# Causal convolution of a gated block: Toeplitz windows from a pre-split kernel in DRAM, and the low part of the rows shared between two engines

**Profiler page.** How to read it: one execution, slowest core, us unless ns; L and a number is a source line. 1 busy time by engine, 2 the same in 40 slices (tenths; PEclk the granted TensorE clock), 3 DMA queues, 4 the chain that set the end, 5 groups by cost and what they waited for, 6 DMA issues and landing times. The chain is left out here.

```text
span 675.6 us, 8496 instructions; the slowest of 8 cores (670.5 to 675.6 us)
## 1 busy us (share of the span) xinstructions
PE 567.0 (84%) x3222; PEld 376.6 (56%) x3222; DVE 589.5 (87%) x840; ACT 303.2 (45%) x358; POOL 265.0 (39%) x159
## 2 busy tenths in 40 slices
PE   1873999999999899996889998988978489879875
PEld 1541777777777677774457633443444245546552
DVE  1798899999999999997896279999999998999942
ACT  2663332223322332221434222244555379999950
POOL 0477567656666666630020000055656700200200
PEclk9797899999999999998999999998979769998978
DMA  7733201111111011101101500000001000000000
GB/s 210 226 111 91 81 32 45 33 32 32 31 47 32 32 32 47 32 1 15 63 1 33 155 0 0 1 0 1 0 1 63 1 0 2 2 1 3 1 17 16
DMA packets 14540, 25.73 MB, mean 38 GB/s; under 512 B 2466, under 2 KB 2850, under 8 KB 14500
## 3 DMA queue, kind: packets, MB, share of 16 engines
q1 hardware_dynamic: 14500, 25.19, 13.0%
HBM read 24.66 MB, written 0.52 MB: 37 GB/s over the span
## 5 line engine op out<-in xcount | busy, mean ns | idle before, releaser
L541 PE MATMUL psum<-sb_kv_high,sb_toeplitz_high 128*128 128x512 f32 x320 | 128.8, 402 | 24.9 <-DVE sb_kv_low L554 24.3
L821 PE MATMUL psum<-sb_region_d,sb_work 128*128 128x512 f32 x256 | 126.7, 625 | 6.4 <-DVE sb_work L1113 4.5
L541 PE MATMUL psum<-sb_kv_high,sb_toeplitz_low 128*128 128x512 f32 x320 | 126.0, 394 | 0.0
L541 PE MATMUL psum<-sb_kv_low,sb_toeplitz_high 128*128 128x512 f32 x320 | 125.8, 393 | 0.0
L467 POOL TENSOR_TENSOR sb_region_c<-sb_region_a,sb_region_b 128x2048 f32<-128x2048 f32 x31 | 116.6, 3760 | 0.0
L554 DVE TENSOR_TENSOR sb_kv_low<-sb_region_c,sb_kv_high 128x2048 fp32r<-128x2048 f32 (+1 forms) x35 | 102.7, 2934 | 2.0 <-ACT sb_kv_high L500 1.9
L494 ACT CAST sb_toeplitz_high<-sb_toeplitz 128x512 fp32r<-128x512 f32 x32 | 19.8, 620 | 160.8 <-PE psum L541 154.5
L541 PEld LDWEIGHTS psum<-sb_kv_high,sb_toeplitz_high 128*128 128x128 f32 x320 | 60.8, 190 | 49.7 <-issue 27.2
L1611 DVE TENSOR_SCALAR_CACHE_REDUCE sb_work<-psum,sb_small 128x1024 f32<-128x1024 f32 x64 | 79.6, 1276 | 1.2 <-ACT sb_region_b L1867 0.6
L589 DVE TENSOR_TENSOR sb_region_c<-psum,sb_region_b 128x2048 f32<-128x2048 f32 x31 | 71.0, 2292 | 3.2
L514 POOL TENSOR_TENSOR sb_toeplitz_low<-sb_toeplitz,sb_toeplitz_high 128x512 fp32r<-128x512 f32 x32 | 42.0, 1312 | 81.2 <-ACT sb_toeplitz_high L494 81.2
(11 more groups left out here) (224 smaller groups left out, 869.9 us busy)
## 6 DMA issues: line engine op xcount, KB each, us to landing
sb_toeplitz<-k_toeplitz SPq DMA_DIRECT2D x32, 256.0 KB, 2.6
sb_x<-x SPq DMA_DIRECT2D x4, 1024.0 KB, 12.2
sb_region_c<-ctx SPq DMA_DIRECT2D x16, 256.0 KB, 5.9
sb_region_d<-L_xattn_Wkv SPq DMA_DIRECT2D x1, 2048.0 KB, 10.3
sb_keys<-L_ffn_weight SPq DMA_DIRECT2D x1, 1024.0 KB, 9.5
sb_x<-L_ffn_expert_w SPq DMA_DIRECT2D x1, 1024.0 KB
sb_x<-L_xattn_Wq SPq DMA_DIRECT2D x1, 1024.0 KB
sb_region_b<-L_xattn_Wp SPq DMA_DIRECT2D x1, 1024.0 KB, 6.3
```

The source lines that it names most:

```text
L541: last = nc.tensor.matmul(m.psum[:, NC * u + lc, :], weights[:, u, block_of], rows[:, u, chunk], start=(mc == 0 and n == 0), stop=(mc == l ...
L821: last = nc.tensor.matmul(out[:, u, :], m.ctx_stage[:, u, c * P:(c + 1) * P], m.w_kv[:, c, column:column + D], start=(c == 0), stop=(c == ...
```

**Starting point.**

- runs of the kernel: 693.31, 680.54, 710.65 us
- profiled execution: time, span of the slowest core: 677.4 us, 675.6 us
- spans of the eight cores: 670.5 to 675.6 us
- VectorE, TensorE, GpSimd busy over the span: 589.5 us (87%), 567.0 us (84%), 265.0 us (39%)
- load block, convolution block: 0 to 59.9 us, 59.9 to about 316 us
- first and last gate of a whole group (L589): start at 76.65 and 305.91 us
- Toeplitz split: ScalarE L494, GpSimd L514, mean of one: 620 ns, 1312 ns
- sync engine issues the first of the small loads (L263): at 13.46 us

**Computes.**

```python
def _L0_xattn_ref(v, k, bias, x1, x2, num_heads):      # v = layernorm(x); x1 = x2 = ctx; num_heads = 8
    B, D, L = v.shape                                  # 8, 256, 512
    H = D // num_heads                                 # 32 groups
    vr, x1r, x2r = (t.reshape(B, H, num_heads, L) for t in (v, x1, x2))
    kv = vr[:, :, :, None, :] * x2r[:, :, None, :, :]  # 64 products of rows per group and batch
    y = irfft(rfft(kv, 2 * L) * rfft(k, 2 * L))[..., :L]   # causal convolution along L, one filter per group
    y = y + kv * skip
    return einsum('bhijl,bhil->bhjl', y, x1r)
x = x + tanh(g_xattn[0]) * _L0_xattn_ref(layernorm(x), k, fside_S2_0, ctx_2048, ctx_2048, 8)
# then: expert layer with a router, cross attention with fake-quantised q, k, v and weights, ternary linear layer
```

**Change tried.** The host no longer prepares the 32 windows of 128x512. It passes the 32 filters reversed and padded, as 32 rows of 640. The load block brings these rows in ahead of the small loads, ScalarE rounds them (between tiles 0 and 1), VectorE subtracts (after tile 2), and the two parts are stored to DRAM. In the convolution each group loads two windows, high and low, straight from there: 128 overlapping rows of 512, each one element further on, into three buffers. The windows come out with the output features reversed within each 128, so the gate reads a turned copy of the context, loaded group by group (128 KB), and the transpose back uses a reversed identity. ScalarE and GpSimd no longer split the filter. GpSimd takes the last 256 of the 2048 columns of kv_low (the last 512 in group 0), with a semaphore of its own; VectorE does the other 1792.

```diff
@@ load_and_transpose
+            sp.dma_start(m.k_rows, io["k_reversed"]).then_inc(k_loaded, 16)
             for dst, src in smalls:
                 sp.dma_start(dst, src).then_inc(small_loaded, 16)
             for t in range(C_BUFFERS, NT):
...
                 load_c(t)
-            for u in range(2):
-                sp.dma_start(m.toeplitz[:, u, :], io["k_toeplitz"][u]).then_inc(m.toeplitz_loaded[u], 16)
+                if t == C_BUFFERS:
+                    sp.wait_ge(k_low_ready, 1)
+                    for part, rows in enumerate(m.k_parts_of_rows):
+                        sp.dma_start(io["k_parts"][part], rows.bitcast(F32)).then_inc(k_stored, 16)
+            sp.wait_ge(k_stored, 32)
+            for g in range(T_BUFFERS):
+                load_windows(sp, m, io, g)
+            for g in range(2):
+                load_turned_ctx(sp, m, io, g)
...
                     if t >= 2:
                         skip_gate(t - 2)
+                    if t == 2:
+                        dve.wait_ge(k_high_ready, 1)
+                        nc.vector.tensor_tensor(m.k_parts_of_rows[1], m.k_rows, m.k_parts_of_rows[0].bitcast(F32), ALU.subtract).then_inc(k_low_ready, 1)
...
             for t in range(NT):
+                if t == 1:
+                    act.wait_ge(k_loaded, 16)
+                    nc.scalar.copy(m.k_parts_of_rows[0], m.k_rows).then_inc(k_high_ready, 1)
                 if t + 2 < NT:
                     normalise(t + 2)
@@ new functions (ROW = 640, T_BUFFERS = 3)
+def window(rows, part, g):
+    return bass.AP(tensor=rows.tensor, offset=(part * NG + g) * ROW, ap=[[1, P], [1, D]])
+def load_windows(sp, m, io, g):
+    u = g % T_BUFFERS
+    for part in range(2):
+        sp.dma_start(m.windows[part][:, u, :].bitcast(F32), window(io["k_parts"], part, g)).then_inc(m.windows_loaded[u][part], 16)
+def load_turned_ctx(sp, m, io, g):
+    sp.dma_start(m.turned_ctx[:, g % 2, :], io["ctx_turned"][g]).then_inc(m.turned_ctx_loaded[g % 2], 16)
@@ convolve (SHARE = NC * WIDE - 256)
             for g in range(2, NG):
-                sp.wait_ge(toeplitz_low, g - 1)
-                sp.dma_start(m.toeplitz[:, g % 2, :], io["k_toeplitz"][g]).then_inc(toeplitz_loaded[g % 2], 16)
+                sp.wait_ge(gated, g - 1)
+                load_turned_ctx(sp, m, io, g)
+                if g + 1 < NG:
+                    sp.wait_ge(conv_done, g - 1)
+                    load_windows(sp, m, io, g + 1)
...
-                nc.scalar.copy(m.toeplitz_high[:, u, :], m.toeplitz[:, u, :]).then_inc(toeplitz_high, 1)
...
                 if g >= 2:
-                    pool.wait_ge(kv_low, g - 2 + NC)
+                    pool.wait_ge(kv_low, g - 2 + NC - 1)
+                    pool.wait_ge(kv_low_last, g - 1)
                 products(nc.gpsimd, g, 0, NC).then_inc(products_ready, 1)
-            def split_toeplitz(g):
+            def split_last(g):
                 u = g % 2
-                pool.wait_ge(toeplitz_high, g + 1)
-                nc.gpsimd.tensor_tensor(m.toeplitz_low[:, u, :], m.toeplitz[:, u, :], m.toeplitz_high[:, u, :].bitcast(F32),
-                                        ALU.subtract).then_inc(toeplitz_low, 1)
-            split_toeplitz(0)
+                chunk = slice((NC - 1) * WIDE if g == 0 else SHARE, NC * WIDE)
+                pool.wait_ge(kv_high, ready(g))
+                nc.gpsimd.tensor_tensor(m.kv_low[:, u, chunk], m.kv[:, u, chunk], m.kv_high[:, u, chunk].bitcast(F32),
+                                        ALU.subtract).then_inc(kv_low_last, 1)
             form(1)
-            split_toeplitz(1)
-            for g in range(2, NG):
-                form(g)
-                split_toeplitz(g)
+            for g in range(NG):
+                split_last(g)
+                if g + 2 < NG:
+                    form(g + 2)
...
-                chunk = slice(lo * WIDE, hi * WIDE)
+                chunk = slice(lo * WIDE, hi * WIDE if g == 0 else SHARE)
...
-                nc.vector.tensor_tensor(four(m.z), four(y), c[:, :, g, :].unsqueeze(2).to_broadcast([P, CB, GW, GW]),
+                nc.vector.tensor_tensor(four(m.z), four(y), turned(g).unsqueeze(2).to_broadcast([P, CB, GW, GW]),
```

More of the change, by code:

```diff
@@ L25 @@
 GW = 8
+ROW = 640
 NG = SEQ // GW
@@ L32 @@
 C_BUFFERS = 8
+T_BUFFERS = 3
 LN_EPS = 1e-5
@@ L72, in allocate @@
     m.ternary = sb("ternary", [P, NC, D], BF16)
+    m.reversal = m.ternary[:, 0, 0:2 * P].bitcast(F32)
     m.ternary_scale = sb("ternary_scale", [P, 1])
@@ L106, in allocate @@
     m.w_kv_loaded = ctx.enter_context(nc.semaphore("w_kv_loaded"))
-    m.toeplitz_loaded = [ctx.enter_context(nc.semaphore(f"toeplitz_loaded{u}")) for u in range(2)]
+    m.windows_loaded = [[ctx.enter_context(nc.semaphore(f"windows_{part}_loaded{u}")) for part in ("high", "low")] for u in range(T_BUFFERS)]
+    m.turned_ctx_loaded = [ctx.enter_context(nc.semaphore(f"turned_ctx_loaded{u}")) for u in range(2)]
     m.experts_loaded = ctx.enter_context(nc.semaphore("experts_loaded"))
@@ L126, in allocate @@
     m.w_kv = d.rearrange("p (c n) -> p c n", c=NC)
+    m.k_rows, *m.k_parts_of_rows = (d[0:NG, i * ROW:(i + 1) * ROW] for i in range(3))
+    m.k_parts_of_rows = [t.bitcast(F32R) for t in m.k_parts_of_rows]
     m.n_int = b[:, 0:2048].bitcast(I16).rearrange("p (u n) -> p u n", u=2)
@@ L143, in allocate, with allocate_windows @@
     return m
+def window(rows, part, g):
+    return bass.AP(tensor=rows.tensor, offset=(part * NG + g) * ROW, ap=[[1, P], [1, D]])
+def allocate_windows(nc, m, ctx):
+    m.windows = [ctx.enter_context(nc.sbuf_tensor(f"sb_windows_{name}", [P, T_BUFFERS, D], F32R)) for name in ("high", "low")]
+    m.turned_ctx = ctx.enter_context(nc.sbuf_tensor("sb_turned_ctx", [P, 2, CB * GW], F32))
+def load_windows(sp, m, io, g):
[4 more added lines that the diff above has]
+    sp.dma_start(m.turned_ctx[:, g % 2, :], io["ctx_turned"][g]).then_inc(m.turned_ctx_loaded[g % 2], 16)
 def allocate_parts(nc, m, ctx):
@@ L149, in allocate_parts @@
                            for name in ("high", "low"))
-    m.toeplitz_high, m.toeplitz_low = (ctx.enter_context(nc.sbuf_tensor(f"sb_toeplitz_{name}", [P, 2, D], F32R))
-                                       for name in ("high", "low"))
 def allocate_later(nc, m, ctx):
@@ L200, in load_and_transpose @@
     small_loaded = sem("small_loaded")
+    k_loaded = sem("k_loaded")
+    k_high_ready = sem("k_high_ready")
+    k_low_ready = sem("k_low_ready")
+    k_stored = sem("k_parts_stored")
     stats_done = sem("stats_done")
@@ L227, in load_and_transpose @@
         (m.bits[:], io["bits"].partition_broadcast(P)),
+        (m.reversal, io["reversal"]),
         (m.router_w[:], io["L0_ffn_router_w"].rearrange("(c p) n -> p c n", p=P)),
@@ L436, in convolve @@
 def convolve(nc, m, io, sem):
-    toeplitz_loaded = m.toeplitz_loaded
-    toeplitz_high = sem("toeplitz_high")
-    toeplitz_low = sem("toeplitz_low")
     first_products = sem("first_products")
@@ L449, in convolve @@
     kv_low = sem("kv_low")
+    kv_low_last = sem("kv_low_last")
     conv_done = sem("conv_done")
@@ L455, in convolve @@
     WIDE = CHUNK * GW * GW
+    SHARE = NC * WIDE - 256
     def four(t):
@@ L488, in _ @@
                 u = g % 2
-                act.wait_ge(toeplitz_loaded[u], 16 * (g // 2 + 1))
                 if g >= 2:
                     act.wait_ge(conv_done, g - 1)
-                nc.scalar.copy(m.toeplitz_high[:, u, :], m.toeplitz[:, u, :]).then_inc(toeplitz_high, 1)
                 for lo, hi in parts(g):
@@ L526, in _ @@
             for g in range(NG):
-                u = g % 2
-                pe.wait_ge(toeplitz_low, g + 1)
+                u, w = g % 2, g % T_BUFFERS
+                for loaded in m.windows_loaded[w]:
+                    pe.wait_ge(loaded, 16 * (g // T_BUFFERS + 1))
                 if g >= 2:
@@ L533, in _ @@
                 for lc in range(NC):
-                    if g == 0 or lc == 0:
-                        pe.wait_ge(kv_low, lc + 1 if g == 0 else g + NC)
+                    if lc == NC - 1:
+                        pe.wait_ge(kv_low_last, g + 1)
+                    elif g == 0 or lc == 0:
+                        pe.wait_ge(kv_low, lc + 1 if g == 0 else g + NC - 1)
                     for mc in range(lc + 1):
-                        block_of = slice((lc - mc) * P, (lc - mc + 1) * P)
+                        block_of = slice((NC - 1 - lc + mc) * P, (NC - lc + mc) * P)
                         chunk = slice(mc * WIDE, (mc + 1) * WIDE)
-                        passes = ((m.toeplitz_high, m.kv_high), (m.toeplitz_high, m.kv_low), (m.toeplitz_low, m.kv_high))
+                        high, low = (t[:, w, block_of] for t in m.windows)
+                        passes = ((high, m.kv_high), (high, m.kv_low), (low, m.kv_high))
                         for n, (weights, rows) in enumerate(passes):
-                            last = nc.tensor.matmul(m.psum[:, NC * u + lc, :], weights[:, u, block_of], rows[:, u, chunk],
```

(23 more changed lines are left out.)

**Effect.** The edit saved 3.2% of the run time.

The changed kernel took 657.5 us (median; 656.7 to 659.2), and its ratio to the kernel before is 0.9676, with a 95% interval of 0.9656 to 0.9696: 3.2% faster, about 22 us. The profiled execution took 659.2 us, its slowest core 657.4 us.

What follows compares the result with a forecast made beforehand. VectorE was taken to limit the convolution: 18 us saved there, less 3 us for the load block and 1 us for the opening, net 14 us off about 679 us, giving 665 us, range 653 to 679.

Steps and rivals of the forecast that it cites:

- The mechanism: Convolution: VectorE limits; GpSimd's products, freed from the Toeplitz chain, start after VectorE's split and stretch neither mix nor gate.
- TensorE's floor: Convolution: the shortest group TensorE's matmuls allow, put at about 6.9 us, close to VectorE's forecast group.
- The group's length: Convolution: VectorE's group falls from 7.6 to about 7.0 us, 30 x 0.6 = 18 us saved.
- the smaller split: VectorE's split in each convolution group: shortened to 1792 columns, about 2.0 us when alone.
- The share itself: GpSimd's 256 columns in the convolution: about 0.5 us, overlapping the split's beginning, charged with 0.4 us.
- The load block: Before the convolution: ScalarE waits for the filter rows before tile 3; 3 us charged against the gain.
- The stall of ScalarE on the filter rows: Load block: a stall of 7 us, some of which ScalarE would have spent waiting for GpSimd anyway.
- The opening: Start of the convolution: GpSimd's first products meet VectorE's at once, charged with 1 us.
- The slower side: Convolution windows land too late to be hidden: at 10 us a group about 750 us; chance of slower 0.05.

**Why the prediction was right, and which terms were off.**

**The main cause.** The kernel became 22 us faster chiefly because GpSimd's products moved away from VectorE's split. In the kernel before, GpSimd formed the products of the next group only after it had split the filter, and that had to wait for the end of a convolution; so the products (3.7 us) began ahead of VectorE's split and held it up, to 3.07 us in the mean (90 to 285 us) where it takes 2.28 alone. VectorE, busy 98.6% of the time, set the pace at 7.6 us a group. The chain in the kernel before, each with the wait ahead of it:

```profile
198.05 0.62 ACT L494 CAST sb_toeplitz_high<-sb_toeplitz 128x512 fp32r<-128x512 f32 x1 [5.71 <-PE psum L541]
198.75 1.30 POOL L514 TENSOR_TENSOR sb_toeplitz_low<-sb_toeplitz,sb_toeplitz_high 128x512 fp32r<-128x512 f32 x1 [3.14 <-ACT sb_toeplitz_high L494]
200.01 3.72 POOL L467 TENSOR_TENSOR sb_region_c<-sb_region_a,sb_region_b 128x2048 f32<-128x2048 f32 x1
```

VectorE's split in the kernel before, in the kernel before with GpSimd's order alone changed, and in the changed kernel (count, us in total, mean ns):

```profile
L554 DVE TENSOR_TENSOR sb_kv_low<-sb_region_c,sb_kv_high 128x2048 fp32r<-128x2048 f32 x26 | 79.9, 3073 | 0.0
L554 DVE TENSOR_TENSOR sb_kv_low<-sb_region_c,sb_kv_high 128x2048 fp32r<-128x2048 f32 x26 | 64.8, 2492 | 0.0
L610 DVE TENSOR_TENSOR sb_kv_low<-sb_region_c,sb_kv_high 128x1792 fp32r<-128x1792 f32 x29 | 65.5, 2260 | 0.0
```

Taken over 30 groups, an estimate from these means, the split's own time accounts for nearly all of the gain: 30 x (3.07 - 2.26) = 24.3 of the 24.6 us between first and last gate, and with GpSimd's order alone 30 x (3.07 - 2.49) = 17.4 of 17.9 us. With nothing changed but that order (products ahead of the filter's split) the kernel before took 0.9724 of its time (0.9641 to 0.9808), where the whole change took 0.9676 (0.9656 to 0.9696).

**The mechanism was forecast.** The prediction named VectorE as the limit in the convolution, said that products freed from the filter's chain would start right after the split and run under the mix and the gate without slowing them, and that TensorE's floor would come next. The trace after shows all of it: products start within 0.1 us of a split's end, mix and gate keep 2.27 and 2.29 us, and TensorE's matmuls follow each other without a gap.

**The group's length was set too high.** The forecast was about 7.0 us a group, 18 us saved; measured are 6.8 us and 24.6 us saved. From start to start, VectorE's gate, split and mix take 2.21 + 2.23 + 2.37 = 6.8 us: the split was charged with 2.4 us (2.0 alone and 0.4 for the overlap with GpSimd's share) and starts only 2.23 us ahead of the mix. TensorE's floor is 6.8, not 6.9 us: with no gap left, 30 matmuls follow each other in that time.

**What the smaller split was to bring fell away.** The prediction counted the shorter split (1792 instead of 2048 columns, about 2.0 us alone) as part of VectorE's relief. Alone, 1792 columns do take 2.02 us (measured in the changed kernel with GpSimd's share put ahead of its products), but beside GpSimd's share they take 2.26 in the mean, nearly as long as 2048 alone (2.28). The share itself was put at 0.5 us by the rate of GpSimd's products and took 0.74. With the share given back to VectorE the kernel took 0.9695 of the kernel before (0.960 to 0.979), not distinguishable from the change, and VectorE's group stayed at 6.8 us.

**The load block was charged too little.** The stall of ScalarE on the filter rows was forecast at 7 us, with 3 us on the path. It was 8 to 10.6 us: on the slowest core the 80 KB were issued at 15.95 us behind the megabyte transfers of x and landed 15.9 us later, where the forecast took 13.5 and 13.0 us from the small load of the kernel before. The block ended 5.3 us later. With the rows loaded at the head of the queue the stall was gone and the block ended 2.9 us earlier; the rest of the 5.3 us is not explained by a run.

**The opening went the other way.** Charged with 1 us because GpSimd's first products would meet VectorE's at once, it became 1.6 us shorter: the first gate follows the block's start after 15.2 instead of 16.8 us. The charge had no ground, for they met in the kernel before as well: there a product of VectorE took 4.19 instead of 0.68 us, after the change two took 4.84 instead of 1.29, the same 3.5 us. What fell away is seen in the traces: GpSimd's filter split had held a split of VectorE (1.59 instead of 0.68 us), and ScalarE had rounded a filter window (0.61 us) before the rows of group 1. No run separates these from the 512 columns of group 0 that GpSimd took over.

**The slower side did not come.** The prediction's main way to a slower kernel was windows that land too late. On the slowest core the overlapping windows landed 4.0 and 4.6 us after their issue (medians), the share in which the DMA engines were busy rose from 11% to 47%, and on none of the eight cores did TensorE wait for a window from 100 to 280 us. The reserve is small: with the share given back to VectorE, windows with the low part of the filter took up to 10.6 us on four cores, TensorE waited for some of them, and the 30 groups took 1.0 to 1.7 us more there.

**The sum.** Net by stretches: -24.6 - 1.6 + 5.3 = -20.9 us, beside about 22 measured; 665 us were forecast, 657.5 came, since the group's term brought 6.6 us more than forecast and the opening 2.6 us more, and the load block took 2.3 us more.

**What the rest of the change is worth.** Against the order alone, the windows from DRAM take the filter's split off ScalarE and GpSimd, which brings the group from 7.0 to 6.8 us (-6.7 us), but the load block ends 4.7 us later (64.4 against 59.7). The two times, 0.9676 and 0.9724, have overlapping intervals, so whether this part pays for itself is not settled; in the profiled executions the mean span of the eight cores is 652.9 us with the whole change and 655.8 with the order alone.

**What to carry to other kernels.**

When VectorE is busy almost all the time, look in the timeline for instructions of one kind with two durations (2.5 and 3.6 us here) and for what GpSimd runs under the long ones: moving GpSimd's work by one place in its own program can be worth more than taking work off VectorE. Work moved to GpSimd brought VectorE nothing here, because the two met, and an order that makes GpSimd wait for ScalarE before it forms what ScalarE needs next closes a ring that can be longer than any engine's work (8.3 us a group here, where VectorE needs 6.8). A small transfer that an engine waits for in program order is better issued ahead of the large ones: that was worth 2.9 us of the load block here.

**What the runs showed of the hardware.**

In these traces VectorE and GpSimd don't slow each other gradually when VectorE's instruction reads two inputs from SBUF (the on-chip memory of the core): the one that starts first runs at its own speed, and the other stands still until it has finished. In the kernel before, GpSimd's product ran from 200.01 to 203.73, and VectorE's split, begun at 202.26, ended at 205.88, 2.15 us after the product, which is nearly its whole time alone (2.28). With GpSimd's order alone changed, VectorE's split began first, at 196.47, and GpSimd's filter split at 196.76: VectorE took 2.47 us (GpSimd's product before it ran on for the first 0.3 us) and GpSimd 3.34 instead of 1.30. The mix, with one input, and the gate, with one of its two inputs in PSUM (TensorE's result memory), kept 2.27 and 2.29 us under the same products.

The Trainium skill says this on the page "SBUF — State Buffer", section "Who interferes with whom": a VectorE instruction with two inputs in SBUF contends with a GpSimd instruction that reads SBUF, and "Issue order, not op shape, decides who blocks." Its section "SBUF: two separate sides" adds that whichever of the two starts first has the shared ports for its whole instruction. The traces agree, with the durations above.
